# Edge scores of a GNN block: two wide products a step instead of seven, with features fetched in whole transfers

## The diff under test

The features of all 128-edge chunks go out to DRAM once, and come back as one transfer with the seven chunks of a step in 21 partitions (three features each); only the first three steps get their features straight from SBUF, one transfer a step. The feature buffer has all 45 steps, so nothing is refilled. `lines` is a table of 128 x 896 with three rows of `line` in a diagonal block for each chunk and two rows shared by all; it is cleared by GpSimd and filled by eight transfers on SyncE's queue. A step's scores are two products, of 512 and 384 columns, in place of seven of 128 columns; the columns add up to the same. The other eight tiles of x are loaded behind the large feature transfer. The addresses of the next step are loaded into registers in two parts of four, in the middle of the main products, in place of eight at once ahead of them.

```diff
 KG = 7
-KROW = 8
+KROW, WIDE = 8, 4
+LOAD_AFTER = {5: 1, 2: 0}
 KRING = 4 * KG
...
-FSLOT = 16
-FBUFS = 3
-NF = -(-NCH // FSLOT)
+NFEAT = 3
+FROWS = NFEAT * KG
+ONES = 2
+DIRECT = 3
 AHEAD = 2
...
         c.take(2 * NT * D)
-        feat_words = c.take(FBUFS * FSLOT * P)
-        feat_rows = feat_words.rearrange("p (s n) -> p s n", s=FBUFS)
+        feat_words = c.take(NG * P)
+        feat_rows = feat_words.rearrange("p (g e) -> p g e", g=NG)
+        lines = c.take(KG * P)
         c = Carve(arena2, A2)
...
         t_dram = nc.dram_tensor("w2_sums_dram", (KT, 2, P, len(STAGED) * NH), F16, kind="Internal").ap()
+        feat_dram = nc.dram_tensor("features_dram", (CROWS, NFEAT, P), F16, kind="Internal").ap()
         rest_dram = nc.dram_tensor("adj_rest_dram", (P, NT * NT * P), F16, kind="Internal").ap()
...
         x_in = [sem(f"x_in{t}") for t in range(NT)]
-        feat_in = [sem(f"feat_in{i}") for i in range(FBUFS)]
+        feat_in = [sem(f"feat_in{i}") for i in range(DIRECT)]
         stage_in = [sem(f"stage_in{i}") for i in range(5)] + [S_["pairs_in"]] * (len(BUFFER_SLOTS) + 1)
...
             sp.dma_start(src_i[:], src_rows.rearrange("(j p) e -> p j e", p=P)).then_inc(S_["src_in"], 16)
-            sp.dma_start(line16[:], line).then_inc(S_["line_in"], 16)
...
-            def load_features(q):
-                r = (NF - 1 - q) * FSLOT
-                for k in (2, 0, 1):
-                    sp.dma_start(feat_rows[k:k + 1, q % FBUFS, :], feat[r % P:r % P + FSLOT, r // P, k, :])\
-                        .then_inc(feat_in[q % FBUFS], 16)
+            def load_features(st):
+
+                g = NG - 1 - st
+                c, j = KG * g % P, KG * g // P
+                sp.dma_start(feat_rows[0:FROWS, g, :], feat[c:c + KG, j, :, :]).then_inc(feat_in[st], 16)
...
             load_x(NT - 2)
+            sp.wait_ge(S_["consts_z"], 4)
+            for i in range(KG):
+                sp.dma_start(lines[NFEAT * i:NFEAT * (i + 1), i * P:(i + 1) * P], line[0:NFEAT, :]).then_inc(S_["line_in"], 16)
+            sp.dma_start(lines[FROWS:FROWS + ONES, :].rearrange("p (i n) -> p i n", i=KG),
+                         line[NFEAT:NFEAT + ONES, :].unsqueeze(1).to_broadcast([ONES, KG, P]))\
+                .then_inc(S_["line_in"], 16)
             sp.wait_ge(S_["feat_ones"], 1)
-            sp.wait_ge(S_["feat_made_a"], 2)
-            sp.wait_ge(S_["feat_made_v"], 1)
-            for q in range(FBUFS):
-                load_features(q)
+            sp.wait_ge(S_["feat_made"], 3)
+            for st in range(DIRECT):
+                load_features(st)
+            sp.wait_ge(S_["feat_rest"], 16)
             for t in range(NT - 3, -1, -1):
...
                 load(i)
-            sp.wait_ge(S_["flag_set"], 1)
-            bad = sp.value_load(flag_i[0:1, 0:1], min_val=0, max_val=P)
-            with sp.If(bad == 0):
-                for q in range(FBUFS, NF):
-                    sp.wait_ge(S_["score_made"], step_of(FSLOT * (NF - 1 - (q - FBUFS))) + 1)
-                    load_features(q)
-            with sp.Else():
-                sp.wait_ge(S_["flag_set"], 1)
             second_x = [i for i, l in enumerate(loads) if l[:2] == ("split", "Wpd")][2]
...
             gp.memset(minus16[:], 0.0).then_inc(S_["consts_z"], 1)
+            gp.memset(lines, 0.0).then_inc(S_["consts_z"], 1)
             gp.wait_ge(S_["consts_z"], 3)
...
             gp.iota(key_iota, [[1, KEYS]], base=0, channel_multiplier=0,
-                    allow_small_or_imprecise_dtypes=True).then_inc(S_["iota_made"], 1)
+                    allow_small_or_imprecise_dtypes=True).then_inc(S_["consts"], 1)
             for o, pattern in ((win_key[:], [[KEYS, NWIN]]),):
...
             gp.dma_start(b1c, b1).then_inc(S_["b1_in"], 16)
+            gp.wait_ge(S_["feat_ones"], 1)
+            gp.wait_ge(S_["feat_out"], 16)
+            gp.dma_start(feat_rows[0:FROWS, 0:NG - DIRECT, :],
+                         feat_dram[0:KG * (NG - DIRECT)].rearrange("(g i) k e -> (i k) g e", i=KG))\
+                .then_inc(S_["feat_rest"], 16)
...
             dve.wait_ge(S_["sources_cut"], 2)
-            dve.wait_ge(S_["feat_made_a"], 1)
-            V.tensor_tensor(feat[:, :, 1, :], sq_i, feat[:, :, 0, :], ALU.subtract).then_inc(S_["feat_made_v"], 1)
+            dve.wait_ge(S_["feat_made"], 1)
+            V.tensor_tensor(feat[:, :, 1, :], sq_i, feat[:, :, 0, :], ALU.subtract).then_inc(S_["feat_made"], 1)
...
             words = feat_words.bitcast(F32)
-            A(words, pair_one.to_broadcast([P, FBUFS * FSLOT * P // 2]), ACT.Copy).then_inc(S_["feat_ones"], 1)
+            A(words, pair_one.to_broadcast([P, NG * P // 2]), ACT.Copy).then_inc(S_["feat_ones"], 1)
             act.wait_ge(S_["sources_cut"], 1)
-            A(feat[:, :, 0, :], low_i, ACT.Square).then_inc(S_["feat_made_a"], 1)
-            A(feat[:, :, 2, :], low_i, ACT.Copy).then_inc(S_["feat_made_a"], 1)
+            A(feat[:, :, 0, :], low_i, ACT.Square).then_inc(S_["feat_made"], 1)
+            A(feat[:, :, 2, :], low_i, ACT.Copy).then_inc(S_["feat_made"], 1)
+            act.wait_ge(S_["feat_made"], 3)
+            act.dma_start(feat_dram.rearrange("(j p) k e -> p j k e", p=P), feat).then_inc(S_["feat_out"], 16)
...
                         degrees(t, (adj,), score[st % 2][:, KG * P + t:KG * P + t + 1])
-                    for c in range(min(KG * g + KG, NCH) - 1, KG * g - 1, -1):
-                        k = c % KG * P
-                        q, f = NF - 1 - c // FSLOT, c % FSLOT * P
-                        if c in (NCH - 1, KG * g + KG - 1) or f == (FSLOT - 1) * P:
-                            pe.wait_ge(feat_in[q % FBUFS], 48 * (q // FBUFS + 1))
-                        ins = T.matmul(score[st % 2][:, k:k + P], feat_rows[:, q % FBUFS, f:f + P], line16[:],
-                                       start=True, stop=True)
+                    if st < DIRECT:
+                        pe.wait_ge(feat_in[st], 16)
+                    elif st == DIRECT:
+                        pe.wait_ge(S_["feat_rest"], 16)
+                    width = min(KG, NCH - KG * g) * P
+                    for c0, c1 in ((0, 512), (512, width)):
+                        ins = T.matmul(score[st % 2][:, c0:c1], feat_rows[:, g, :], lines[:, c0:c1], start=True,
+                                       stop=True)
                     ins.then_inc(S_["score_made"], 1)
...
-                pe.wait_ge(S_["line_in"], 16)
+                def load_places(st, part):
+                    pe.load(place[st % 2][part * WIDE:(part + 1) * WIDE],
+                            place_row[0:1, NG - 1 - st, part * WIDE:(part + 1) * WIDE])
+
+                pe.wait_ge(S_["line_in"], 16 * (KG + 1))
                 for st in range(AHEAD):
...
                 pe.wait_ge(S_["places_made"], 1)
-                pe.load(place[0], place_row[0:1, NG - 1, :])
+                for part in range(KROW // WIDE):
+                    load_places(0, part)
                 for st in range(NG):
...
                           for r in place[st % 2][0:n]]
-                    if g:
-                        pe.load(place[(st + 1) % 2], place_row[0:1, g - 1, :])
                     pe.wait_ge(S_["src_made"], st + 1)
...
                             ins.then_inc(S_["mains_done"], 1)
+                        if g and i in LOAD_AFTER:
+                            load_places(st + 1, LOAD_AFTER[i])
+                    if g and n <= max(LOAD_AFTER):
+                        load_places(st + 1, LOAD_AFTER[max(LOAD_AFTER)])
                 pe.wait_ge(S_["joined"], NSUP - 1 - DSPLIT[1][0] // SUP)
```

More of the change, by code:

```diff
@@ L317, in build @@
         ones16 = sb("ones16", [P, 2], F16)
-        line16 = sb("line16", [P, P], F16)
         win_key = sb("win_key", [P, NWIN], F32)
@@ L514, in slow_window @@
             return b[:, 0:OWN].rearrange("p (d t) -> p t d", t=NT)
-        NCONST = 7
+        NCONST = 8
         block = ctx.enter_context(nc.Block())
@@ L790, in _ @@
                                  ALU.mult, ALU.add))
-            dve.wait_ge(S_["consts"], NCONST - 1)
+            dve.wait_ge(S_["consts"], NCONST - 2)
             V.scalar_tensor_tensor(place16[:, 0:CG], ends_i[:, CG:2 * CG], NT / 2, ends_i[:, 3 * CG:4 * CG], ALU.mult,
@@ L842, in short_path @@
                 dve.wait_ge(S_["slot_keys_v"], 1)
-                dve.wait_ge(S_["feat_made_a"], 2)
+                dve.wait_ge(S_["feat_made"], 3)
                 def take(u):
@@ L901, in long_path @@
                 isd_diagonals(1)
-            dve.wait_ge(S_["iota_made"], 1)
             dve.wait_ge(S_["consts"], NCONST)
@@ L1466, in _ @@
                 last_note[0] = None
-                for b in range(FBUFS):
-                    act.wait_ge(feat_in[b], 48)
+                for b in range(DIRECT):
+                    act.wait_ge(feat_in[b], 16)
+                act.wait_ge(S_["feat_rest"], 16)
+                act.wait_ge(S_["line_in"], 16 * (KG + 1))
                 with act.Fori(0, NT) as g:
@@ L1666, in _ @@
```

(4 more changed lines are left out.)

## The program it belongs to

```python
def _gcn_conv(x, W, b, src, dst, inv_sqrt_deg, n_nodes):
    h = x @ W
    norm = inv_sqrt_deg[src] * inv_sqrt_deg[dst]
    msg = h[src] * norm[:, None]
    out = jax.ops.segment_sum(msg, dst, num_segments=n_nodes)
    return out + b
...
    deg = jax.ops.segment_sum(jnp.ones_like(dst, dtype=x.dtype), dst, num_segments=n)
    inv_sqrt_deg = jnp.where(deg > 0, jax.lax.rsqrt(jnp.maximum(deg, 1.0)), 0.0)
    h = _gcn_conv(x, W1, b1, src, dst, inv_sqrt_deg, n)
    h = jax.nn.relu(h)
    out = _gcn_conv(h, W2, b2, src, dst, inv_sqrt_deg, n)
    return out
...
x = x + gnn(layernorm(x), ...)
x = x + ffn(layernorm(x), ...)
```

## Where the time went without the edit

| | |
|---|---|
| median of three executions | 756.65 us |
| profiled execution, its own time | 759.1 us |
| its span | 757.3 us |
| TensorE matmul busy | 697.6 us (92%), 4092 products |
| VectorE, ScalarE, GpSimd busy | 435.0, 330.8 and 122.6 us |
| mean granted TensorE clock | 0.963 |
| score products (line 1747) | 313, 31.0 us busy, 251 ns each |
| main products (line 1787) | 313, 47.1 us busy, 251 ns each |

### Its profile

The page is one execution under the profiler, slowest core; times in us unless marked ns, Lnnn a source line. Parts: engine busy times, 40 slices in busy tenths (PEclk is TensorE's granted clock), DMA queues, the critical chain, the costliest instruction groups (busy, mean ns, idle before and its releaser), DMA issues.

```text
span 757.3 us, 11124 instructions
## 1 busy us (share of the span) xinstructions
PE 697.6 (92%) x4092; PEld 384.6 (51%) x4092; DVE 435.0 (57%) x873; ACT 330.8 (44%) x643; POOL 122.6 (16%) x162
## 2 busy tenths in 40 slices
PE   4477688999799999999999999999999999899996
PEld 3466565555354555555544444444455576344443
DVE  7489544234553114676889758538767669833212
ACT  5366564366547756777654644210343254000000
POOL 1249870000000000100100000008400010300000
PEclk9798687999899999999999999999999999999998
DMA  4500002154344430363302383307220050021011
GB/s 133 207 5 4 3 4 88 42 152 123 105 134 146 152 132 1 130 224 141 152 23 88 107 269 129 112 1 272 66 71 1 4 175 1 1 83 56 29 55 50
DMA packets 24079, 69.50 MB, mean 92 GB/s; under 512 B 4503, under 2 KB 7319, under 8 KB 24016
## 3 DMA queue, kind: packets, MB, share of 16 engines
q1 hardware_dynamic: 18256, 46.40, 18.9%
q0 software_dynamic: 5760, 22.22, 8.0%
HBM read 55.38 MB, written 12.98 MB: 90 GB/s over the span
## 4 chain that ended last, share of the span: by engine, by line
PE 67%; DVE 11%; ACT 7%; DMA 6%; issue 4%; POOL 3%; SPq 2%; ACTq 0%; POOLq 0%; DVEq 0%
PE psum L1911 19%; PE psum L1948 18%; PE psum L2038 11%; PE psum L1976 8%; DMA stage<-in_W 4%; PE psum L1787 4%; DVE arena L953 3%; PE psum L1708 2%; ACT arena L1355 2%; ACT junk L1500 2%; PE psum L1747 2%; DVE arena L1209 2%; ACT arena L1497 1%; DMA arena<-arena 1%; ACT junk L1333 1%
## 5 line engine op out<-in xcount | busy, mean ns | idle before, releaser
L1911 PE MATMUL psum<-arena 128*128 128x417 f16 (+1 forms) x864 | 154.6, 340 | 1.6 <-DVE arena L1030 1.6
L1948 PE MATMUL psum<-arena 128*128 128x512 f16 x630 | 136.4, 379 | 0.0
L1911 PEld LDWEIGHTS psum<-arena 128*128 128x128 f16 x864 | 84.2, 98 | 71.3 <-DVE arena L1030 2.5
L2038 PE MATMUL psum<-arena 128*128 128x512 f16 (+1 forms) x480 | 106.1, 381 | 0.6 <-DVE arena L1226 0.6
L1948 PEld LDWEIGHTS psum<-arena 128*128 128x128 f16 x630 | 61.6, 98 | 73.8
L1708 PE MATMUL psum<-adj,arena 128*128 128x417 f16 (+3 forms) x480 | 91.4, 351 | 4.5 <-DVE val L1024 4.3
L1976 PE MATMUL psum<-arena,adj 128*128 128x512 f16 (+3 forms) x400 | 87.8, 379 | 0.0
L2038 PEld LDWEIGHTS psum<-arena 128*128 128x128 f16 (+1 forms) x480 | 48.4, 101 | 56.8 <-issue 1.6
L1708 PEld LDWEIGHTS psum<-adj,arena 128*128 128x128 f16 (+1 forms) x480 | 47.6, 100 | 45.7 <-issue 5.6
L1289 DVE SCALAR_TENSOR_TENSOR arena<-psum,small,arena 128x512 f32<-128x512 f32 (+1 forms) x40 | 27.6, 745 | 63.7 <-PE psum L2038 46.1
L1976 PEld LDWEIGHTS psum<-arena,adj 128*128 128x128 f16 (+3 forms) x400 | 40.1, 100 | 44.5
(11 more groups left out here) (286 smaller groups left out, 833.1 us busy)
## 6 DMA issues: line engine op xcount, KB each, us to landing
stage<-in_W SPq DMA_DIRECT2D x32, 384.0 KB, 3.1
arena<-in_x SPq DMA_DIRECT2D x18, 512.0 KB, 6.7
stage<-in_W SPq DMA_DIRECT2D x17, 512.0 KB, 3.3
w_sums_dram<-arena POOLq DMA_DIRECT2D x12, 640.0 KB, 6.4
arena<-w_sums_dram POOLq DMA_DIRECT2D x10, 768.0 KB, 6.4
stage<-in_WT SPq DMA_DIRECT2D x12, 512.0 KB, 3.8
out<-arena POOLq DMA_DIRECT2D x9, 512.0 KB, 2.9
arena<-in_W SPq DMA_DIRECT2D x5, 512.0 KB
```

Source lines behind the costliest of these rows:

```text
L1911: ins = T.matmul(bank[3 * (mt % 2) + j][0:m, 0:n], w1_slot[mt][:, wp, k, 0:m], t1T[tp][:, k, n0:n0 + n], start=(k == 0 and q == 0), stop=( ...
L1948: ins = T.matmul(bank[BANKS[g][r]], first_factor(g, hp, k, r), t_buf[g % 2][:, k, wp, :], start=(k == 0 and q == 0 and not onto), stop=(k ...
L2038: ins = T.matmul(bank[q0 + j][0:m, :], yp[:, k, t * P:t * P + m], wp[:, k, j * 512:(j + 1) * 512], start=(k == 0 and q == 0), stop=(k == F ...
```

## Expected

The prediction took the 45-step adjacency building until about 120 us, chained through TensorE, ScalarE and VectorE, to set the end. Gains of 6.5 us (stall) and 5 us (steps) sum to 11.5 us, giving 745 us, range 738 to 751 us.

## Measured

The edit hardly moved the run time (-0.46%).

| | before | changed |
|---|---|---|
| median, us (7 runs each) | 757.3 (756.31 to 758.82) | 753.8 (749.94 to 755.87) |
| ratio, with its 95% interval | | 0.9954 (0.9935 to 0.9973) |
| profiled execution, its time and span, us | 759.1, 757.3 | 752.55, 750.7 |
| score products, number and busy us | 313, 31.0 | 90, 30.6 |
| main products, number and busy us | 313, 47.1 | 313, 54.2 |

The change is faster by 3.5 us, half a per cent, by its interval 2 to 5 us.

What follows compares the result with a forecast made beforehand.

Steps and rivals of the forecast that it cites:

- a stall that goes away: TensorE's 8.58 us wait for the fourth feature block behind eight x loads goes; 6.5 us gained after 2 us taken back.
- shorter steps: While building the adjacency matrix, about 25 steps not held by GpSimd and VectorE gain 0.2 us each, 5 us.
- the split register loads: Before the main products, weight loads stand 21.5 us in 41 waits without releaser; splitting can bring more than wide products.
- a trip of the features through DRAM: Step 3 waits for features stored from about 9 us, landing near 17 us, wanted near 15 us; 2 us taken back.
- hold up the statistics: Slower case: features land near 30 us, late x makes VectorE and GpSimd stall later steps; near 760 us, slower 0.06.
- The wide products: Score products, two for seven over the same 896 columns: about the same time, 0.05 to 0.1 us less per step.

## Review

### Why it was faster, and by less than forecast

The forecast was 745 us (738 to 751 us): 6.5 us from a stall that goes away, and 5 us from shorter steps, mostly by the split register loads. The time is 753.8 us, ratio 0.9954 (0.9935 to 0.9973). The direction was right, the size was not, and the step that failed is the 5 us from shorter steps: cutting the register load of eight addresses in two cost time and won none.

**The main cause of the gain is the order of the transfers.** Before the change TensorE stood 8.58 us before step 6 because the fourth block of features was queued behind eight loads of x. With the loads of x put ahead of the feature transfer again, the changed kernel took 760.28 us, slower than the kernel before (757.73 us in the same series). With nothing but the order of the transfers changed in the kernel before, it took 749.13 us (ratio 0.9876, 0.9853 to 0.9899), and 747.7 us in a second build of the same program. The stall was therefore worth 8.6 to 10.1 us by itself, about what the trace showed. The forecast took 2 us off for a trip of the features through DRAM and so put the gain at 6.5 us; in the changed kernel the order was worth 760.28 less 753.8, which is 6.5 us. This term came out as forecast.

**The trip through DRAM came out as estimated.** It was put near 17 us with a wait of 2 us; the features landed at about 17.2 us, and TensorE waited 1.53 us. The forecast also feared that x, loaded behind the features, would hold up the statistics. The lead of the trace over the kernel before fell from 7.86 us at step 6 to 6.04 us at step 19, but was 7.71 us again at step 30, so nothing of that lasted.

**The wide products bring nothing that shows.** They were put at 0.05 to 0.1 us a step. With seven products in place of two the changed kernel took 754.16 us against 753.8 us, a difference within the noise. The products stream the same 896 columns: the two take 0.40 us at the full clock and 0.75 us at the lower one, the seven 0.41 and 0.75 us.

**The split register loads were forecast as a gain and are a loss.** The reading was that 21.5 us of unexplained idle time before the weight loads of the main products would shrink if the load of eight addresses were cut in two; together with the wide products that was put at 0.2 us in each of 25 steps, a size that no row gave. Undone in the changed kernel, the time fell from 753.8 to 750.81 us; added to the kernel with only the order changed, it rose from 749.13 to 755.75 us. The split thus costs 3.0 to 6.6 us in place of winning 5, and it is where the forecast was lost: 757.3 us less 6.5 us for the order and plus 3.0 us for the split is the 753.8 us measured. That the sum fits so closely is partly luck, as each of these differences is known to some 1.5 us at best.

Three rows show why the split had little to win. The 21.5 us are idle time of the weight loads; in the same stretch the main products themselves stood only 10.1 us with no releaser shown, in 23 waits. A load of four takes 331 ns and one of eight 591 ns, so a step has 662 ns of loads in place of 591. And one gap of up to about 0.5 us became two of 0.24 to 0.28 us: between step 6 and step 44, 19 gaps became 48 when the split was added to the kernel with only the order changed. The single load stands ahead of the wait for VectorE's one-hot matrix (8 such waits, 3.8 us, with the order alone), and with the split these waits are gone. All in all TensorE's idle time in these 38 steps stayed nearly the same in that kernel, 20.2 us with one load and 18.4 us with two.

The Trainium skill, "DMA: Bandwidth & Descriptors", section "Latency and other measured facts", gives a `tensor_load` a floor of about 600 ns. By that floor two loads would cost a step an estimated 1.2 us; the trace has 331 ns for a load of four, so here the measurement decides, and the split adds 71 ns of loads a step.

What stays open is why the split costs as much as it does. The 3.0 us by which it lengthened the 38 steps do not appear as more idle time, but as 4.8 us more of matmul time at a lower granted clock (0.82 against 0.86); in the changed kernel it is 3.9 us more (0.86 against 0.92). Over whole executions the mean granted clock is 0.968 with the split and 0.977 without in the one kernel, and 0.970 against 0.977 in the other, so the lower clock goes with the split. Whether it is the cause of the loss or a companion isn't shown. Also open is what else the change costs: with one register load it took 750.81 us, 1.7 to 3.1 us more than the two builds with the order alone. In the traces its step 6 begins 0.8 us later, after a wait of 1.0 us for the features' trip through DRAM, so this trip is one candidate; no run tested it alone.

### What to carry to other kernels

A small transfer that an engine will soon wait for belongs ahead of large ones in the queue; that order alone gave 8.6 us here, more than the rewrite that it came with. Idle time for which a profile names no releaser should be traced to its instruction before it is counted as a gain, and on the engine that does the work: of 21.5 us before weight loads, the products stood 10.1 us. The register load of eight had a row of its own, 590 ns in the trace of the kernel before; what cutting it in two would cost needed a trace of a load of four. In both kernels tried here one load ahead of the main products was faster than two among them.

### What was not expected of the hardware

A register load on TensorE costs 331 ns for four registers and 591 ns for eight, hence by estimate from these two about 65 ns a register and 70 ns besides, and in the steps that TensorE binds most of it shows as a gap between products (0.24 to 0.28 us and up to about 0.5 us). The large feature transfer took 5.4 us from issue to landing ahead of the loads of x, and 10.5 us among eight loads of x of 512 KB, although it was on another engine's queue: another queue did not keep it clear of them.
